# Weight loads from ScalarE between the units of a mixture of experts, and three token tiles of shared units put last

## The diff under test

The gate's bias is loaded in `half_rows`. The weight loads of the routed experts go to ScalarE's DMA queue: four in `half_rows`, two in `gate1`, two in `route`, and the other eight in `moe`, one after every third unit. In `moe` the token tiles 13 to 15 are only scattered at first (interleaved with tiles 1 to 3), and their six shared units come after the routed ones, into a tile of their own (`late`). The eight reads of the sums go out at once, are added between the last units, and the result is stored in two pieces. Six buffers hold token tiles instead of four. In `gelu_ffn` GpSimd's additions are done tile by tile, and begin once VectorE has split the tokens.

```diff
-EARLY = 4
+EARLY = 8
+UNITS_PER_WALL = 3
...
# gelu_ffn, GpSimd
-            for i, add in enumerate(adds):
-                if i:
-                    pool.wait_ge(based, i)
-                    pool.wait_ge(tokens_in, 16)
-                pool.tensor_tensor(xo[:, :, :], xo[:, :, :], add[:, :, :], ALU.add).then_inc(based, 1)
-            pool.wait_ge(based, len(adds))
+            pool.wait_ge(x_split, NCH)
             pool.wait_ge(b3_loaded, 16)
+            if tokens is not None:
+                pool.wait_ge(tokens_in, 16)
+            done = 0
             for t in range(NT):
-                pool.tensor_tensor(xo[:, t, :], xo[:, t, :], b3[:, :], ALU.add).then_inc(based, 1)
+                for i in range(len(adds) + 1):
+                    if i:
+                        pool.wait_ge(based, done)
+                    pool.tensor_tensor(xo[:, t, :], xo[:, t, :], adds[i][:, t, :] if i < len(adds) else b3[:, :], ALU.add).then_inc(based, 1)
+                    done += 1
...
# gate1
-        @block.sync
-        def _(sp):
-            sp.dma_start(gate_bias[:, :], bias_dram).then_inc(bias_loaded, 16)
+        @block.scalar
+        def _(act):
+            for e in range(NCH, NCH + 2):
+                act.dma_start(wall[:, e, :, :], a["wm16"][e]).then_inc(wall_in[SH], 16)
...
-            dve.wait_ge(bias_loaded, 16)
...
# half_rows, SyncE
             sp.dma_start(gw[:, :, :], a["gw"]).then_inc(gw_loaded, 16)
+            sp.dma_start(gate_bias[:, :], row_of(a, "gate_bias")).then_inc(gw_loaded, 16)
...
-            for e in range(EARLY):
-                sp.dma_start(wall[:, e, :, :], a["wm16"][e]).then_inc(wall_in[SH], 16)
...
# half_rows, ScalarE, at the end of each chunk c
+                act.dma_start(wall[:, c, :, :], a["wm16"][c]).then_inc(wall_in[SH], 16)
...
# route
+        @block.scalar
+        def _(act):
+            for e in range(NCH + 2, EARLY):
+                act.dma_start(wall[:, e, :, :], a["wm16"][e]).then_inc(wall_in[SH], 16)
...
# moe
-    NSHARED = NT * SH
-    NU = NSHARED + NROUTED
-    RX, RY, RM = 4, 3, 8
+    FIRST = 13
+    NSHARED = SH * FIRST
+    NU = SH * NT + NROUTED
+    RX, RY, RM = 6, 3, 8
...
+    scatter_only = deque(range(FIRST, NT))
+    sequence = []
+    for t in range(FIRST):
+        sequence.append(("tokens", t, t))
+        if t and scatter_only:
+            sequence.append(("tokens", scatter_only.popleft(), None))
+    sequence += [("routed", i, FIRST + i) for i in range(NROUTED)]
+    sequence += [("tokens", t, t + NROUTED) for t in range(FIRST, NT)]
...
# moe, SyncE
-            for j in range(NT):
-                load(j)
-                if j >= RX - 1 and EARLY + j - RX + 1 < E1:
-                    e = EARLY + j - RX + 1
-                    sp.dma_start(wall[:, e, :, :], a["wm16"][e]).then_inc(wall_in[SH], 16)
+            begun = a["sums"][0][:T, :].rearrange("(t p) d -> p t d", p=P)
+            for p in range(NT):
+                load(p)
+                if p == RX - 1:
+                    sp.dma_start(begun[:, FIRST:, :], x_sb[:, FIRST:, :]).then_inc(based, 16)
...
-                if i == RX:
+                if i == 4:
                     sp.wait_ge(y_done, NSHARED)
-                    sp.dma_start(a["sums"][0][:T, :].rearrange("(t p) d -> p t d", p=P), x_sb[:, :, :]).then_inc(based, 16)
+                    sp.dma_start(begun[:, :FIRST, :], x_sb[:, :FIRST, :]).then_inc(based, 16)
+            for p in range(NT + NROUTED, len(sequence)):
+                load(p)
...
             for c in range(NCH):
                 x = slice(TPC * c, TPC * c + TPC)
-                sp.dma_start(x_sb[:, x, :], rows[0][:, x, :]).then_inc(back[c % 2], 16)
-                sp.dma_start(other[:, x, :], rows[1][:, x, :]).then_inc(back[c % 2], 16)
-                if c >= 1:
-                    sp.wait_ge(summed, c)
-                    x = slice(TPC * (c - 1), TPC * c)
-                    sp.dma_start(result[:, x, :], x_sb[:, x, :]).then_inc(stored, 16)
-            sp.wait_ge(summed, NCH)
-            sp.dma_start(result[:, NT - TPC:, :], x_sb[:, NT - TPC:, :]).then_inc(stored, 16)
-            sp.wait_ge(stored, 16 * NCH)
+                sp.dma_start(x_sb[:, x, :], rows[0][:, x, :]).then_inc(back[c], 16)
+                sp.dma_start(other[:, x, :], rows[1][:, x, :]).then_inc(back[c], 16)
+            for lo, hi, n in ((0, FIRST, NCH), (FIRST, NT, NCH + 1)):
+                sp.wait_ge(summed, n)
+                sp.dma_start(result[:, lo:hi, :], x_sb[:, lo:hi, :]).then_inc(stored, 16)
+            sp.wait_ge(stored, 32)
...
# moe, ScalarE, in the loop over units
+                e = EARLY + u // UNITS_PER_WALL
+                if u % UNITS_PER_WALL == 0 and e < E1:
+                    act.dma_start(wall[:, e, :, :], a["wm16"][e]).then_inc(wall_in[SH], 16)
...
# moe, VectorE
+            def merge(c):
+                x = slice(TPC * c, TPC * c + TPC)
+                dve.wait_ge(back[c], 32)
+                dve.tensor_tensor(x_sb[:, x, :], x_sb[:, x, :], other[:, x, :], ALU.add).then_inc(summed, 1)
...
+                if u >= NU - 2:
+                    merge(u - (NU - 2))
+            dve.wait_ge(summed, NCH)
+            dve.wait_ge(y_done, NU)
+            dve.tensor_tensor(x_sb[:, FIRST:, :], x_sb[:, FIRST:, :], late[:, :, :], ALU.add).then_inc(summed, 1)
```

More of the change, by code:

```diff
@@ L1481, in add @@
                 dve.wait_ge(y_ready, t + 1)
-                dve.wait_ge(based, len(adds) + t + 1)
+                dve.wait_ge(based, (len(adds) + 1) * (t + 1))
                 dve.tensor_tensor(dst[:, t, :], y[t % 4][:, :], xo[:, t, :], ALU.add).then_inc(summed, 1)
@@ L1954, in _, with gate1 @@
             pair(NP - 1, last=True)
-def gate1(nc, a, sco, bias_dram, meta):
+def gate1(nc, a, wall, wall_in, sco, gate_bias, meta):
     ctx, sb, ps, sem = phase(nc, "gate1")
@@ L1974, in gate1 @@
         tot = sb("tot", [P, NT])
-        gate_bias = sb("gate_bias", [P, E1])
-        iota_ready, chain, bias_loaded = sem("iota_ready"), sem("chain"), sem("bias_loaded")
+        iota_ready, chain = sem("iota_ready"), sem("chain")
         block = ctx.enter_context(nc.Block())
-        @block.sync
-        def _(sp):
-            sp.dma_start(gate_bias[:, :], bias_dram).then_inc(bias_loaded, 16)
+        @block.scalar
+        def _(act):
+            for e in range(NCH, NCH + 2):
+                act.dma_start(wall[:, e, :, :], a["wm16"][e]).then_inc(wall_in[SH], 16)
         @block.gpsimd
@@ L2035, in _, with half_rows @@
             link(dve.tensor_tensor(meta[:, :, :E1], sco[:, :, :], over(tot[:, :], E1), ALU.mult))
-def half_rows(nc, a, src, sco, wall, wall_in, half_ident, before, every, ident):
+def half_rows(nc, a, src, sco, gate_bias, wall, wall_in, half_ident, before, every, ident):
     ctx, sb, ps, sem = phase(nc, "m_ln")
@@ L2156, in _ @@
             turn(0)
-            pe.wait_ge(gw_loaded, 16)
+            pe.wait_ge(gw_loaded, 32)
             for c in range(NCH):
@@ L2161, in _, with route @@
                 logits(c)
-def route(nc, a, meta, slots, tile_e, before, every):
+def route(nc, a, wall, wall_in, meta, slots, tile_e, before, every):
     ctx, sb, ps, sem = phase(nc, "route")
@@ L2256, in moe, with routed, token_tile @@
     NJ = (EI + P - 1) // P
-    NSHARED = NT * SH
-    NU = NSHARED + NROUTED
-    RX, RY, RM = 4, 3, 8
+    FIRST = 13
+    NSHARED = SH * FIRST
+    NU = SH * NT + NROUTED
+    RX, RY, RM = 6, 3, 8
     PRODUCTS = ((0, 0), (0, 1), (1, 0))
+    def routed(u):
+        return NSHARED <= u < NSHARED + NROUTED
+    def token_tile(u):
+        return u // SH if u < NSHARED else (u - NROUTED) // SH
     def tile_of(u):
-        return u // SH if u < NSHARED else NT + u - NSHARED
-    def first_unit(j):
-        return SH * j if j < NT else NSHARED + j - NT
+        return FIRST + u - NSHARED if routed(u) else token_tile(u) + (NROUTED if u >= NSHARED else 0)
+    units_of = {}
+    for u in range(NU):
+        units_of.setdefault(tile_of(u), []).append(u)
     def last_unit(j):
-        return SH * j + SH - 1 if j < NT else NSHARED + j - NT
-    turn_at = {max(first_unit(j) - 2, -1): j for j in range(1, NT + NROUTED)}
+        return units_of[j][-1]
+    turn_at = {max(units_of[j][0] - 2, -1): j for j in range(1, len(units_of))}
+    scatter_only = deque(range(FIRST, NT))
[6 more added lines that the diff above has]
+    sequence += [("tokens", t, t + NROUTED) for t in range(FIRST, NT)]
+    place = {j: p for p, (_, _, j) in enumerate(sequence) if j is not None}
     def expert(engine, u):
-        if u < NSHARED:
-            return E1 + u % SH
+        if not routed(u):
+            return E1 + (u if u < NSHARED else u - NROUTED) % SH
         i = u - NSHARED
@@ L2289, in moe @@
         ye = [sb(f"ye{i}", [P, D]) for i in range(RY)]
+        late = sb("late", [P, NT - FIRST, D])
         we, ids = sb("we", [P, RM]), sb("ids", [P, RM], U32)
@@ L2301, in moe @@
```

(78 more changed lines are left out.)

## The computation

```python
E = 16; K = 4; G = 4; TG = 2; NS = 2; H = 256; I = 352
def _L1_ffn_ref(hidden_states, gate_w, gate_bias, gate_proj, up_proj, down_proj, shared_gate_w, shared_up_w, shared_down_w):
    x = hidden_states.reshape(-1, H)
    topk_idx, topk_w = _gate(x, gate_w, gate_bias)      # sigmoid scores, 2 of 4 groups, 4 experts of them
    combine_w = (jax.nn.one_hot(topk_idx, E, dtype=x.dtype) * topk_w[..., None]).sum(1)
    g = jnp.einsum('th,eih->tei', x, gate_proj)
    u = jnp.einsum('th,eih->tei', x, up_proj)
    act = jax.nn.silu(g) * u
    y = jnp.einsum('tei,ehi,te->th', act, down_proj, combine_w)
    sg = x @ shared_gate_w.T
    su = x @ shared_up_w.T
    y = y + jax.nn.silu(sg) * su @ shared_down_w.T
    return y.reshape(orig_shape)
...
x = x + _L1_ffn_ref(_layernorm(x, axis=-1), ...)
```

## The kernel as it stood

| what | us |
|---|---|
| median of 3 executions | 4105.3 (4104.58 to 4134.17) |
| the profiled execution, its own time | 4127.61 |
| span of the profiled execution | 4125.8 |
| TensorE busy | 3467.4 (84%) |
| VectorE busy | 2536.9 (61%) |
| ScalarE busy | 1934.2 (47%) |
| GpSimd busy | 1253.1 (30%) |
| `half_rows` begins | 3615.8 |
| first work of TensorE in `moe` | 3688.3 |
| last product of TensorE | 4092.6 |

### One profiled run, no edit

How to read it: one execution, slowest core, us unless ns; L and a number is a source line. 1 busy time by engine, 2 the same in 40 slices (tenths; PEclk the granted TensorE clock), 3 DMA queues, 4 the chain that set the end, 5 groups by cost and what they waited for, 6 DMA issues and landing times. The chain is left out here.

```text
span 4125.8 us, 65889 instructions
## 1 busy us (share of the span) xinstructions
PE 3467.4 (84%) x23063; PEld 1581.2 (38%) x23063; DVE 2536.9 (61%) x4809; ACT 1934.2 (47%) x3861; POOL 1253.1 (30%) x624
## 2 busy tenths in 40 slices
PE   4999999526983899999999875899999996848997
PEld 1333332415771232232322243233333224536775
DVE  5778775373115778776777255777777762544565
ACT  1677776321111256565566532255555562413442
POOL 2000000253221001000000140377777774324454
PEclk7999997756996899999999787799999998869998
DMA  1000000177761000000000030100000000345445
GB/s 48 10 14 10 13 7 3 71 276 244 238 213 52 24 16 13 16 9 20 9 9 5 7 99 21 32 13 17 13 19 11 9 5 13 116 153 178 90 84 117
DMA packets 162877, 238.77 MB, mean 58 GB/s; under 512 B 35779, under 2 KB 132490, under 8 KB 155658
## 3 DMA queue, kind: packets, MB, share of 16 engines
q1 hardware_dynamic: 142362, 209.12, 16.0%
q0 software_dynamic: 19056, 24.88, 3.3%
q10 hardware_dynamic: 1152, 0.79, 0.1%
HBM read 136.16 MB, written 68.92 MB: 50 GB/s over the span
## 5 line engine op out<-in xcount | busy, mean ns | idle before, releaser
L1115 DVE TENSOR_REDUCE a_part_max<-a_wb 128x1 f32<-128x512 f32 (+1 forms) x2048 | 1168.5, 627 | 285.6 <-PE a_wb L1187 276.4
L1067 ACT ACTIVATE a_e<-a_sc 128x512 f32<-128x512 f32 (+1 forms) x1472 | 798.4, 598 | 751.8 <-PE a_sc L1218 748.6
L1187 PE MATMUL a_wb<-a_ks,a_qs 96*128 96x512 f16 (+1 forms) x2048 | 747.4, 372 | 31.8 <-DVE a_part_max L1115 13.8
L1025 POOL TENSOR_TENSOR a_part_sum<-a_part_sum,a_e 128x2048 f32<-128x2048 f32 x128 | 581.1, 4540 | 138.6 <-ACT a_e L1067 75.6
L633 DVE TENSOR_REDUCE xa_part_max<-xa_mx 128x2 f32<-128x802 f32 x512 | 474.3, 987 | 145.7 <-PE xa_mx L737 143.1
L1218 PE MATMUL a_sc<-a_qs,a_ks 97*128 97x512 f16 (+1 forms) x1472 | 547.3, 385 | 12.8 <-DMA a_qs<-a_neg_max 8.0
L569 ACT ACTIVATE xa_e<-xa_sc 128x512 f32<-128x512 f32 (+1 forms) x832 | 446.0, 596 | 152.6 <-PE xa_sc L724 145.4
L1187 PEld LDWEIGHTS a_wb<-a_ks,a_qs 96*128 96x128 f16 x2048 | 200.2, 98 | 641.2 <-DVE a_part_max L1115 475.5
L1018 POOL TENSOR_TENSOR a_em<-a_e,a_later 128x512 f32<-128x512 f32 x64 | 81.1, 1267 | 943.2 <-ACT a_e L1067 933.0
L1241 PE MATMUL a_po<-a_e,a_v 128*32 128x512 f32 (+1 forms) x2432 | 325.6, 608 | 1.7 <-ACT a_dc L1038 1.0
L760 PE MATMUL xa_po<-xa_e,xa_v 128*32 128x256 f32 (+1 forms) x3328 | 281.4, 412 | 7.2 <-ACT xa_oc L619 2.6
(11 more groups left out here) (352 smaller groups left out, 4431.9 us busy)
## 6 DMA issues: line engine op xcount, KB each, us to landing
experts_w_up<-in_we SPq DMA_DIRECT2D x32, 1024.0 KB, 7.1
wall<-expert_halves SPq DMA_DIRECT2D x18, 1088.0 KB, 6.6
experts_w_down<-in_we SPq DMA_DIRECT2D x32, 512.0 KB
a_qs<-a_stage SPq DMA_DIRECT2D x360, 32.0 KB, 1.9
moe_xr<-sorted_rows SPq DMA_DIRECT2D x79, 136.5 KB
a_ks<-a_stage SPq DMA_DIRECT2D x336, 32.0 KB, 1.9
choose_whole<-in_wm SPq DMA_DIRECT2D x18, 544.0 KB, 8.8
expert_halves<-choose_cut SPq DMA_DIRECT2D x18, 544.0 KB, 7.5
```

Of the source, the lines that this page charges most:

```text
L1025: pool.tensor_tensor(part_sum[:, :, :], part_sum[:, :, :], e[:, (nkt * n + kt) % ering, :, :], ALU.add).then_inc(part_added, 1)
L1067: act.activation(e[:r, m % ering, j, :], sc[(HG * m + j) % NSC][:r, :], ACT.Exp, scale=scale).then_inc(exp_done, 1)
L1115: dve.tensor_reduce(part_max[:, j, t, k:k + 1], src[:, :mxw], AX.X, ALU.max).then_inc(unit_taken, 1)
L1187: last = pe.matmul(dst[:, :mxw], qs[:STACK, j, n % NQ, P * t:P * t + P], ks[:STACK, g % 2, j, mxs[k]:mxs[k] + mxw], start=True, stop=True)
```

## Timing with the edit

Run time stayed within half a per cent, down by 0.47%.

The kernel after takes 4097.6 us (median of 20 executions, 4081.56 to 4117.51), the kernel before 4109.4 us in the same comparison (20 executions, 4088.03 to 4139.73, the first three among them). The ratio on record is 0.9953, with a 95% interval of 0.9934 to 0.9973: 19 us faster, between 11 and 27. It is not the quotient of the two medians, which is 0.9971 (12 us) and lies in the same interval. The forecast was 4070.

A forecast was written before the change was run, and what follows sets the result against it. The prediction took TensorE's chain of 111 units, one per 3.33 us, then the last two scatter-adds and the reading of the sums, to set the end. Gains of 6, 8, 16 and 5 us sum to 35: 4070 us, between 4044 and 4094.

The forecast's parts named there:

- The stall at the start of the units: Start of the units in `moe`: a third of VectorE's unnamed 16.0 and 9.5 us stops goes, 8 us.
- The tail: End of `moe`: six units run over the last scatter-add; reading and storing end at 4110, a gain of 16 us.
- The gate's bias, loaded earlier and with weight loads put in its place: Ahead of `moe`: VectorE's 10.3 us wait goes, 4 us go back beside the stores of the halves; net 6 us.
- The additions on GpSimd: Feed-forward stages: additions beginning later and in small pieces compete less with VectorE, worth 5 us.
- The strongest counter-case: Routed units in `moe`: token scatters no faster, TensorE idles 25 us, the stall stays, time about 4115 us.

## Looking back

### Why the prediction was wrong

The kernel became 0.47% faster (interval 0.27% to 0.66%), from a median of 4109.4 to one of 4097.6 us, where 35 us less, 4070, had been forecast, with a range up to 4094. **The main cause of the measured gain is the new order of GpSimd's additions in the two feed-forward stages:** put alone into the kernel before, they gave a ratio of 0.9964 (0.9935 to 0.9994) beside 0.9953 of the whole change, and the trace from the first feed-forward stage on was as short, 1700.7 and 1700.4 us (1710.3 before). The rebuilt last mixture of experts gave next to nothing that these runs can tell from zero: its shorter tail was lost again at its start.

- **The stall at the start of the units, forecast to shrink by 8 us: this is the step that failed.** VectorE's unnamed waits of 25.5 us were put down to DMA engines busy with weights, which the new loads would relieve; 8.9 us of them were also only the ordinary wait for the first unit's products. Instead TensorE took 18.6 us more from its first work there to its last product (409.6 to 428.2 us), an error of 27 us. With `moe` as before and only the additions changed it took 415.9, so the loss is 12 to 19 us. In the kernel after, TensorE stands still early in the shared units, busy for 6.0 of 35 us. This stand belongs to GpSimd's indirect scatters of token tiles issued back to back. With six token buffers instead of four, and one early tile that is only scattered, the first burst grew from 24 scatters to 36 and ended 45.4 us behind its start instead of 30.6. Holding the first scatter back until four results were there let five results come at full pace, and moved the stand into the burst; with the scatters in fours at first the result of the thirteenth unit came 55.2 us after TensorE's first work instead of 103.5; with no weight loads in the first 14 units the stand stayed, and grew with a burst of 44. The trace of before could have warned: from 3723 to 3760 us its DMA engines had a share of 0.83 and TensorE was busy for 36.5 of 37 us, and its stand had ended 4 us behind the end of the burst.
- **The tail, forecast at 16 us: right.** The stretch from TensorE's last product to the end fell from 28.0 to 12.5 us, by 15.5. The six late units cover the last scatter-adds and most of the reading; the store stays behind it all.
- **The gate's bias, loaded earlier and with weight loads put in its place, forecast at 6 us net: 0.** The stage that chooses the experts (`gate1`) lost the wait (27.0 to 17.3 us, 9.7 less), but the stage ahead of it, which stores the tokens' halves (`half_rows`), became 9.8 us longer (31.4 to 41.2) where 4 had been guessed; in the three other kernels with these loads it took 39.1 to 39.7. ScalarE's waits there for the stores of the halves rose from 7.9 to 16.9 us, and a store of 256 KB landed after a median of 5.0 us instead of 3.0, beside weight loads from ScalarE's queue. In the kernel with the additions alone, whose bias and loads are as before, the two stages took 30.2 and 27.2 us. The Trainium skill, DMA: Bandwidth & Descriptors, section Queues, rings and completion order, says that each DMA engine takes turns between the queues that have work for it; the trace is in line with that, as the stores became slower, 5.0 instead of 3.0 us, while another queue was at work; no run moved these loads alone.
- **The additions on GpSimd, forecast at 5 us: the mechanism was right, the size was a third of what came.** The second feed-forward stage fell from 111.8 to 100.0 us, and the stretch with the first one by 3.0, 15 us together. VectorE's cast of a quarter of the tokens took up to 9.33 us beside GpSimd's addition of 9.79 us over all tokens, and 0.69 us once the additions came later and in small pieces; TensorE stood for 9.59 us behind it. The Trainium skill, SBUF — State Buffer, section Who interferes with whom, has a rule for this: when an instruction of VectorE, a cast in its two-port mode among them, uses the pair of ports that it shares with GpSimd, the engine that comes second "fully blocks" until the other's instruction ends. This trace agrees, since the cast began 1.0 us behind the addition and ended 0.6 us behind its end.
- **The strongest counter-case**, that TensorE would wait for the last token scatters ahead of the first routed unit, did not come, and that was luck: TensorE waited 0.9 us for sorted rows, as the scatters took 98.6 us (105.6 before) and the shared units were late themselves. With the scatters paced and the stand gone, it did wait, 11.8 us. The time that the prediction gave for this case, 4115, doesn't follow from its own terms: 25 us lost against 27 gained (6, 16 and 5) is about 4103.

By the traces the terms are -15 (additions), 0 (bias and its loads), -15.5 (tail), +18.6 (start of the units) and +1.6 (ahead of them): 10 us less. The medians say 12, the ratio 19, with an interval of 11 to 27. One trace of each kernel can't settle this difference. That the additions gave 10 us more than was guessed hid part of the missed step.

### What to carry to other kernels

An unnamed wait on several engines at once is to be set beside what each other engine does in that stretch, before it is put down to the DMA engines. More buffers ahead of a queue of scatters let more of them run in one burst, and here the burst stopped TensorE and the engines that read its results; the number of buffers was not changed alone. A large elementwise instruction on GpSimd should lie where VectorE's short ones don't stand behind it; here it was also cut into pieces.

### What the hardware showed that was not expected

While GpSimd issued indirect scatters back to back, one each 1.27 us, the readers of TensorE's results came late, by 12 to 38 us in the kernel after, and TensorE itself got gaps of up to 1.8 us between multiplications for which the profile shows no wait. This set in some 11 us behind the first scatter, and 19 us behind it where the first scatter was held back. The next result was read 4 to 9 us behind the last scatter of the burst. Groups of four with a pause between them, and scatter-adds at one in 3.33 us later in `moe`, left TensorE at its pace. The DMA engines had a share of 0.42 in the stand of the kernel after. What TensorE's signals wait for in it (the descriptors that GpSimd writes, the completions of the scatters, or something else) was not tried and stays open.
